# Finer widths, a one-tile loop body and single weight buffers in the expert stage of a small vision-transformer block

## The edit

The four widths 128, 152, 192 and 224 become seven: 128, 144, 160, 176, 192, 208 and 224. The loop body of the expert stage on TensorE holds one tile in place of two, in a nested loop. Each weight matrix has one buffer in place of two; it is loaded in four pieces of 256 KB, each as soon as the product with the same piece of the tile before is done. Expert 1's weights are no longer loaded during the attention. The transpose of the next tile's rows and of the last tile's result always stand at the same place. At the dispatch one and two products on constants ("I") stand ahead of and behind the last chunk's product.

```diff
@@ -49,7 +49,7 @@
 FC = F // P
 CAP = 224
 CR = CAP // 2
-WIDTHS = (128, 152, 192, CAP)
+WIDTHS = tuple(range(128, CAP + 1, 16))
 BLOCKS = -(-N // CAP)
 EROWS = -(-BLOCKS * CAP // 64) * 64
 EPS = 1e-5
@@ -78,6 +78,7 @@
 
 RANK_BANK = [7, 7, 2, 6, 7]
 COUNT_BANK = 3
+IDLE_BANK = 0
 PE_EXTRA = {
     (2, "a"): [("W", 0)],
     (3, "a"): [("X", 0)],
@@ -92,7 +93,7 @@
     (6, "b"): [("F", 3), ("R", 2)],
     (7, "a"): [("W", 3), ("K", 2)],
     (7, "b"): [("F", 1), ("X", 3), ("W", 4), ("R", 3), ("X", 4), ("D", 0), ("R", 4), ("D", 1), ("K", 3), ("D", 2),
-               ("K", 4), ("C", 4), ("D", 3), ("D", 4)],
+               ("K", 4), ("C", 4), ("D", 3), ("I", 1), ("D", 4), ("I", 2)],
 }
 ACT_EXTRA = {
     (3, "a"): [("X", 0)],
@@ -268,8 +269,8 @@
         past_sum = sb("past_sum", [1, E])
         width_of = sb("width_of", [1, E], I32)
 
-        wi_sb = sb("wi_sb", [P, 2, KD, F])
-        w2_sb = sb("w2_sb", [P, 2, FC, D])
+        wi_sb = sb("wi_sb", [P, KD, F])
+        w2_sb = sb("w2_sb", [P, FC, D])
         x_sb = sb("x_sb", [CR, 2, 2, DW])
         to = sb("to", [CR, 2, 2], I32)
         row_gate = sb("row_gate", [CR, 2])
@@ -290,8 +291,8 @@
         pos_ready = sem("pos_ready")
         const_in = sem("const_in")
         attn_in = sem("attn_in")
-        wi_in = [sem(f"wi_in{i}") for i in range(2)]
-        w2_in = [sem(f"w2_in{i}") for i in range(2)]
+        wi_in = [sem(f"wi_in{q}") for q in range(FC // 2)]
+        w2_in = [sem(f"w2_in{q}") for q in range(FC // 2)]
         cleared = sem("cleared")
         rows_ready = sem("rows_ready")
         const_ready = sem("const_ready")
@@ -392,41 +393,56 @@
             sp.wait_ge(cleared, 1)
             clear(expert_rows[:, 0:CAP, :], rows_ready)
 
-            def load_wi(e, i):
-                sp.dma_start(wi_sb[:, i, :, :],
-                             wi[bass.ds(e, 1), :, :].rearrange("a (k p) f -> p (a k) f", p=P)
-                             ).then_inc(wi_in[i], 16)
-
-            def load_w2(e, i):
-                sp.dma_start(w2_sb[:, i, :, :],
-                             w2[bass.ds(e, 1), :, :].rearrange("a (k p) d -> p (a k) d", p=P)).then_inc(w2_in[i], 16)
+            def load_wi(e, q):
+                own = slice(2 * q * P, 2 * (q + 1) * P)
+                sp.dma_start(wi_sb[:, :, own],
+                             wi[bass.ds(e, 1), :, own].rearrange("a (k p) f -> p (a k) f", p=P)
+                             ).then_inc(wi_in[q], 16)
+
+            def load_w2(e, q):
+                own = slice(2 * q * P, 2 * (q + 1) * P)
+                sp.dma_start(w2_sb[:, 2 * q:2 * q + 2, :],
+                             w2[bass.ds(e, 1), own, :].rearrange("a (k p) d -> p (a k) d", p=P)).then_inc(w2_in[q], 16)
 
             def load_x(row, i):
                 sp.dma_start(x_sb[:, i, :, :], rows[bass.ds(row, CAP), :].rearrange("(p r) d -> p r d", r=2)
                              ).then_inc(x_in[i], 16)
 
+            def next_wi(t, e):
+
+                for q in range(FC // 2):
+                    sp.wait_ge(up_done, FC // 2 * (t - 1) + q + 1)
+                    load_wi(e, q)
+
+            def next_w2(t, e):
+
+                for q in range(FC // 2):
+                    sp.wait_ge(down_done, FC // 2 * (t - 1) + q + 1)
+                    load_w2(e, q)
+
             def load_tile(t, i, row, e):
 
-                sp.wait_ge(up_done, FC // 2 * (t - 1))
-                load_wi(e, i)
                 sp.wait_ge(xT_done, t - 1)
                 sp.wait_ge(to_ready, t - 1)
                 load_x(row, i)
-                sp.wait_ge(down_done, t - 1)
-                load_w2(e, i)
-
-            for i in range(2):
-                load_wi(i, i)
-                load_w2(i, i)
+                next_wi(t, e)
+                next_w2(t, e)
+
+            for q in range(FC // 2):
+                load_wi(0, q)
+            for q in range(FC // 2):
+                load_w2(0, q)
 
             sp.dma_start(out[N:N + CAP, :].rearrange("(p r) d -> p r d", r=2), spare[:, :, 0:D]).then_inc(out_begun, 16)
             for c in range(NC):
                 n = rows_of(c)
                 sp.wait_ge(h2_ready, c + 1)
                 sp.dma_start(out[c * P:c * P + n, :], h[0:n, c, :]).then_inc(out_begun, 16)
+            next_wi(1, 1)
             sp.wait_ge(scattered, 16 * TOPK * NC)
-            for i in range(2):
-                load_x(i * EROWS, i)
+            load_x(EROWS, 1)
+            load_x(0, 0)
+            next_w2(1, 1)
             with sp.Fori(1, E // 2) as k:
                 for i in range(2):
                     t = 2 * k + i
@@ -911,11 +927,13 @@
                     dve.wait_ge(y_out, 32 * (t - 1))
                 if not (isinstance(t, int) and t == 0):
                     dve.wait_ge(y_ready, 2 * t)
+                if isinstance(t, int) and t == 0:
+                    dve.wait_ge(x_in[0], 16)
                 dve.tensor_copy(row_gate[:, :], x_sb[:, i, :, D + 1]).then_inc(gates_ready, 1)
                 dve.tensor_copy(to[:, i, :], x_sb[:, i, :, D].bitcast(I32)).then_inc(to_ready, 1)
 
             def result(t, i):
-                dve.wait_ge(down_done, t + 1)
+                dve.wait_ge(down_done, FC // 2 * (t + 1))
                 dve.tensor_copy(yT[:, :, :], ps[:, DOWN:DOWN + KD, 0:CAP]).then_inc(yT_ready, 1)
                 dve.wait_ge(yo_done, t + 1)
                 dve.wait_ge(gates_ready, t + 1)
@@ -1063,9 +1081,9 @@
 
             def extra(i, at):
                 for stage, c in PE_EXTRA.get((i, at), ()):
-                    if stage == "F":
+                    if stage in ("F", "I"):
                         for _ in range(c):
-                            dense(COUNT_BANK)
+                            dense(COUNT_BANK if stage == "F" else IDLE_BANK)
                         continue
                     n = rows_of(c)
                     bank = CHUNK_BANK[c]
@@ -1208,40 +1226,47 @@
                 up_to(len(WIDTHS) - 1)
 
 
-            def up(t, i, k, w):
+            def up(t, w):
 
                 def product(n):
-                    pe.wait_ge(wi_in[i], 16 * (k + 1))
                     pe.wait_ge(xT_ready, t + 2)
                     for q in range(FC // 2):
+                        pe.wait_ge(wi_in[q], 16 * (t + 1))
                         pe.wait_ge(hid_ready, FC // 2 * t + q + 1)
                         for f in (2 * q, 2 * q + 1):
                             dst = ps[:, UP + q, (f % 2) * CAP:(f % 2 + 1) * CAP].rearrange("p (r n) -> p r n", r=2)
                             for m in range(KD):
-                                mm = pe.matmul(dst[:, :, 0:n], wi_sb[:, i, m, f * P:(f + 1) * P],
+                                mm = pe.matmul(dst[:, :, 0:n], wi_sb[:, m, f * P:(f + 1) * P],
                                                x_T[:, m, :].rearrange("p (r n) -> p r n", r=2)[:, :, 0:n],
                                                start=(m == 0), stop=(m == KD - 1))
                         mm.then_inc(up_done, 1)
-                        if q == 1 and i == 1:
-                            result_T(t - 1)
 
                 by_width(w, product)
 
-            def down(t, i, k, w):
+            def next_rows_T(t, i, k, end):
+
+                with pe.If(i > 0):
+                    with pe.If(k < end // 2 - 1):
+                        rows_T(t + 1, 0, k + 1)
+                with pe.Else():
+                    rows_T(t + 1, 1, k)
+
+            def down(t, i, k, end, w):
 
                 def product(n):
-                    pe.wait_ge(w2_in[i], 16 * (k + 1))
                     for f in range(FC):
                         if f % 2 == 0:
+                            pe.wait_ge(w2_in[f // 2], 16 * (t + 1))
                             pe.wait_ge(hid_ready, FC // 2 * (t + 1) + f // 2 + 1)
-                        if f == FC - 2 and i == 0:
-                            rows_T(t + 1, 1, k)
+                        if f == FC - 2:
+                            next_rows_T(t, i, k, end)
                         for m in range(KD):
                             dst = ps[:, DOWN + m, 0:CAP].rearrange("p (r n) -> p r n", r=2)
-                            mm = pe.matmul(dst[:, :, 0:n], w2_sb[:, i, f, m * P:(m + 1) * P],
+                            mm = pe.matmul(dst[:, :, 0:n], w2_sb[:, f, m * P:(m + 1) * P],
                                            hidT[:, f, :].rearrange("p (r n) -> p r n", r=2)[:, :, 0:n],
                                            start=(f == 0), stop=(f == FC - 1))
-                    mm.then_inc(down_done, 1)
+                        if f % 2:
+                            mm.then_inc(down_done, 1)
 
                 by_width(w, product)
 
@@ -1256,16 +1281,13 @@
 
             def tiles(first, end, sized):
                 with pe.Fori(first // 2, end // 2) as k:
-                    w = width(2 * k) if sized else None
-                    up(2 * k, 0, k, w)
-                    with pe.If(k > first // 2):
-                        result_T(2 * k - 1)
```

(13 more changed lines are left out.)

## The computation

```python
h = tokens(x, W, b, cls_token, pos_embedding)            # 16 x 37 x 256
h = h + attention(layernorm(h), wq, wk, wv, wo)          # 16 heads, 4 key/value heads
xg = layernorm(h).reshape(8, 74, 256)                    # 8 groups of 74 tokens
logits = einsum('gth,he->gte', xg, w_router)             # 8 experts
probs = softmax(logits); idx = top_k(probs, 2)
dispatch = one_hot(position_of_token_in_expert, 128)     # nothing is dropped at 74 tokens in a group
combine = probs[..., None] * dispatch
expert_in = einsum('gth,gtec->gech', xg, dispatch)
hid = gelu(einsum('gech,ehf->gecf', expert_in, wi))      # wi: 8 x 256 x 1024
expert_out = einsum('gecf,efh->gech', hid, wo)           # wo: 8 x 1024 x 256
return h + einsum('gech,gtec->gth', expert_out, combine)
```

## Where the time went without the edit

| | before |
|---|---|
| median of 3 runs | 172.07 us (168.57 to 173.93) |
| the profiled execution | 168.3 us |
| its span in the trace | 166.5 us |
| TensorE matmul busy | 147.2 us (88%) |
| VectorE / ScalarE / GpSimd busy | 72.7 / 58.7 / 47.5 us |
| up products, L1221 | 40.9 us busy |
| down products, L1241 | 37.3 us busy |
| bytes moved by DMA | 28.59 MB, mean 172 GB/s |

### One profiled run, no edit

How to read it: one execution, slowest core, us unless ns; L and a number is a source line. 1 busy time by engine, 2 the same in 40 slices (tenths; PEclk the granted TensorE clock), 3 DMA queues, 4 the chain that set the end, 5 groups by cost and what they waited for, 6 DMA issues and landing times.

```text
span 166.5 us, 3107 instructions
## 1 busy us (share of the span) xinstructions
PE 147.2 (88%) x1071; PEld 132.5 (80%) x1072; DVE 72.7 (44%) x237; ACT 58.7 (35%) x121; POOL 47.5 (29%) x70
## 2 busy tenths in 40 slices
PE   5999899899998999789927999999999999999810
PEld 1887567798997778489917999998999999999700
DVE  2647698867899687670020210251122321231120
ACT  0303365453674742544201423425260343422000
POOL 3002210000407268773000330427006150427051
PEclk9999999999999999959996999999999999999975
DMA  5999999000102003032785079999979979442213
GB/s 171 360 365 401 389 381 343 29 0 4 33 4 98 32 0 118 6 123 58 235 287 166 4 258 273 309 200 297 301 240 275 274 217 300 152 53 28 28 11 48
DMA packets 19267, 28.59 MB, mean 172 GB/s; under 512 B 2255, under 2 KB 13972, under 8 KB 19252
## 3 DMA queue, kind: packets, MB, share of 16 engines
q1 hardware_dynamic: 15716, 24.44, 43.5%
q0 software_dynamic: 2528, 3.12, 10.8%
q10 hardware_dynamic: 1008, 0.82, 1.5%
HBM read 22.48 MB, written 5.91 MB: 171 GB/s over the span
## 4 chain that ended last, share of the span: by engine, by line
PE 68%; DVE 11%; issue 7%; POOL 6%; ACT 3%; POOLq 1%
PE ps L1221 24%; PE ps L1241 21%; PE ps L955 5%; PE ps L1051 4%; PE ps L1024 3%; PE ps L1254 2%; PE ps L973 2%; DVE stats L704 2%; PE ps L1185 2%; DVE prob L775 1%; DVE top L771 1%; ACT probT L591 1%; POOL rows L506 1%; POOL root L484 1%; POOLq L189 1%
## 5 line engine op out<-in xcount | busy, mean ns | idle before, releaser
L1221 PE MATMUL ps<-x_T,wi_sb 128*128 128x192 f32 (+2 forms) x256 | 40.9, 319 | 5.3 <-issue 4.5
L1221 PEld LDWEIGHTS ps<-x_T,wi_sb 128*128 128x128 f32 x256 | 38.8, 204 | 6.5 <-issue 5.3
L531 POOL DMA_INDIRECT out<-y_sb,to x16 | 23.5, 1469 | 63.0 <-DVE y_sb L923 60.6
L1241 PE MATMUL ps<-hidT,w_sb 128*128 128x192 f32 (+2 forms) x256 | 37.3, 301 | 0.3 <-ACT hidT L650 0.3
L650 ACT ACTIVATE hidT<-ps 128x448 f32<-128x448 f32 x32 | 17.4, 543 | 54.0 <-PE ps L1221 54.0
L1241 PEld LDWEIGHTS ps<-hidT,w_sb 128*128 128x128 f32 x256 | 35.5, 190 | 0.5 <-ACT hidT L650 0.5
L923 DVE TENSOR_SCALAR y_sb<-ps,row_gate 112x256 f32<-112x256 f32 x16 | 7.0, 479 | 28.0 <-PE ps L1254 28.0
L955 PE MATMUL ps<-w_tok_sb,patches_sb 128*128 128x256 f32 (+1 forms) x60 | 15.0, 403 | 0.0
L905 DVE COPY x_T<-ps 128x448 f32<-128x448 f32 x7 | 4.4, 624 | 21.3 <-PE ps L1185 21.3
L955 PEld LDWEIGHTS ps<-w_tok_sb,patches_sb 128*128 128x128 f32 (+1 forms) x60 | 11.2, 196 | 3.0 <-DMA w_tok_sb<-in_w_tok 0.8
L919 DVE COPY yT<-ps 128x448 f32<-128x448 f32 x8 | 5.0, 624 | 18.1 <-PE ps L1241 18.1
(11 more groups left out here) (126 smaller groups left out, 176.6 us busy)
## 6 DMA issues: line engine op xcount, KB each, us to landing
wi_sb<-in_wi SPq DMA_DIRECT2D x8, 1024.0 KB, 6.3
w_sb<-in_w SPq DMA_DIRECT2D x8, 1024.0 KB, 7.5
rows<-spare SPq DMA_DIRECT2D x1, 1904.0 KB, 11.0
x_sb<-rows SPq DMA_DIRECT2D x8, 238.0 KB, 3.9
patches_sb<-in_patches SPq DMA_DIRECT2D x6, 296.0 KB, 5.0
w_tok_sb<-in_w_tok ACTq DMA_DIRECT2D x6, 128.0 KB, 5.8
out<-h SPq DMA_DIRECT2D x4, 128.0 KB, 1.7
cst<-in_consts SPq DMA_DIRECT2D x1, 296.5 KB, 7.5
```

Source lines behind the costliest of these rows:

```text
L531: pool.indirect_dma_start(out=out, out_offset=bass.IndirectOffsetOnAxis(ap=to[:, i, r:r + 1], axis=0), in_=y_sb[:, i, r, :], in_offset=Non ...
L1221: mm = pe.matmul(dst[:, :, 0:n], wi_sb[:, i, m, f * P:(f + 1) * P], x_T[:, m, :].rearrange("p (r n) -> p r n", r=2)[:, :, 0:n], start=(m = ...
L1241: mm = pe.matmul(dst[:, :, 0:n], w2_sb[:, i, f, m * P:(m + 1) * P], hidT[:, f, :].rearrange("p (r n) -> p r n", r=2)[:, :, 0:n], start=(f ...
```

## Timing with the edit

Slower: a run takes 4.0% more time than it did.

The changed kernel takes 174.97 us (median of 4 runs, 173.79 to 175.66) beside 170.32 us for the kernel before: 1.040 times as long, 95% interval 1.035 to 1.046. It is slower, not faster. Such ratios are of the runs in the faster of two states in which these kernels run (about 168 us for the kernel before), while a median is of all its runs.

The account below looks back on a forecast made before the run. TensorE was taken to set the expert stage's end; 2.9 + 1.3 + 2.8 - 2.5 = 4.5 us off the median of 172.07 us gave about 167.5 us, with 160 to 176 us 8 times in 10.

Parts of the forecast that it names:

- The widths' gain of 2.9 us: Expert-stage products: finer widths save 2.5 us at the three 192-column tiles and about 0.4 us at the 152s.
- The hole at the first entry: Odd tile's first code entry: hole costs about 5.6 us; an already fetched loop body may avoid it, half counted, 2.8 us.
- The fillers' 1.3 us: First tile after the dispatch pause: starts at clock 0.54, losing about 1.3 us, which fillers in that pause should return.
- The single buffers' 2.5 us of stalls: Expert-stage weight loads: the next tile's 2 MB must land within one tile; loading takes 8.5 us, 2.5 us of stalls charged.
- The way to a slower kernel that the prediction named: Expert weights: 1 KB-row loads at 220 GB/s need about 11 us per tile, seven tiles wait; about 180 us.

## Looking back

### Why the prediction was wrong

The prediction was 167.5 us, faster, with a range of 160 to 176 us; the kernel took 174.97 us, inside a range wide enough to hold it, but 4% slower than before. **The main cause is the step from four widths to seven: with the four widths put back and all else of the change kept, the kernel took 167.0 us, 8.0 us less than the changed one.** The seven code blocks cost time in two ways: pauses at the choice, for which the prediction had no term, and a longer hole on the first pass, which it named and then counted as a gain. The products got shorter by less than half of what it had counted on.

- **The choice among the widths: the term that was missing.** A tile's width is found by comparing down a chain; the widths in use need 3 to 6 comparisons with seven blocks, where they needed 2 or 3 with four. The prediction counted products only, and had no term for this. In the trace TensorE's pauses ahead of the up products of tiles 3 to 8 went from 0.15 us to 5.40 us. With four widths in the same one-tile body they were 2.04 us, so 3.4 us come with the seven blocks and most of the rest with the body (1.7 us with four widths). With the same seven blocks chosen by a balanced tree of 2 or 3 comparisons the pauses of these tiles fell to 1.81 us, and the kernel took 169.74 us, 5.2 us less. A comparison was worth 0.2 to 0.4 us at the four tiles that had fewer of them by the tree and still paused; at the two tiles where the tree left no pause it was 0.07 and 0.15 us at least. A tile that has 3 comparisons in both kept its pause (0.52 and 0.41 us). The Trainium skill (page "Advanced Engine Details and Errata", section "Control Flow Timing") gives about 108 ns for a compare-and-branch. At those four tiles the runs show two to four times that for one level of the choice, and the measurement decides.
- **The widths' gain of 2.9 us: it was 1.2 us.** The prediction took the three tiles at 192 to be spread evenly over 160, 176 and 192. Two of them stay at 192 and one went to 176; two of the three tiles at 152 went to 144 and one to 160. Beside the run with the four widths put back, the tile at 176 took 0.8 us less for both products, those at 144 took 0.4 us less each, and the one at 160 took 0.5 us more: without pauses, tiles 2 to 8 took 65.93 us in place of 67.09 us. A mean over unknown counts was used as if it were a size; the counts decide. Nor did the 1.2 us show in the total: at full clock the kernel before needs 65.94 us for these tiles, so the rest of the change took 1.15 us back. What in it did so was not separated.
- **The hole at the first entry: half of 5.6 us was to be saved; it grew instead.** Before, TensorE stood 4.38 us between the first tile and the second and lost 1.89 us at half clock; after, it stood 5.30 us between up and down of the first tile, 0.46 us ahead of the second, and its first down product took 3.04 us longer, most of it at 0.51 of the clock: 8.80 us in place of 6.27 us. The prediction did name the danger, that the first jump from up to down passes over more code, and then set it off against the gain. That step failed: with four widths the one-tile body has no such hole, with seven it has one of 5.3 us. That it is a wait for code on the first pass was shown by moving one block in the kernel with the tree: with the 192-column blocks of up and down side by side, the hole between them went away, and 4.12 us appeared ahead of the up product, where six blocks then had to be passed. One packet came on the instruction queue in each of these holes. That kernel took 176.18 us, mostly because a second hole of 3.41 us came ahead of the second tile, whose up product then took 2.4 us longer than with the tree alone. The Trainium skill says (page "Runtime: NRT & Kernel Launch", section "Instruction fetch mechanics") that a taken branch to a target outside the current window of two pages forces a fetch of that page before the engine can go on. On the first pass this case agrees. On the later passes it does not: the changed kernel's first pass brought four packets from 75 to 92 us, and then none came on that queue to 160 us, though every tile branched back over all 14 blocks; there the measurement decides.
- **The fillers' 1.3 us: the size is near.** The first up product went from 7.14 to 5.48 us, 1.66 us less, as its clock went from about half to full. It also began 0.83 us later, so about 0.8 us was left. Of this late start 0.55 us are a longer pause between the copy of the tile's rows and the product (0.34 us before, 0.89 us after); with four widths and the two-tile body put back and the fillers kept it was 0.46 us, so little of it is the fillers' own. No run leaves the fillers out alone, so that it was they who kept the clock up is not shown by itself.
- **The single buffers' 2.5 us of stalls: none came.** In the changed kernel no product waits for weights; a piece of 256 KB landed in a median of 3.5 us (up weights) and 4.2 us (down weights), with most of a tile's time to do it in. With four widths and two-tile body put back, so that in the main single buffers and fillers were left of the change, the kernel took 0.993 of the time before (0.985 to 1.000). The way to a slower kernel that the prediction named, loads at 220 GB/s that starve the products, is therefore not what happened; no row shows that rate as a limit, and in the kernel before a stretch of 4.3 us in which 746 of 916 packets were under 2 KB moved 286 GB/s. The prediction set 8.5 us of loading against the narrowest tile's time; the seven later tiles took 9.8 us on average in the kernel before, so that the loads had room.

The sum by the traces, against the kernel before, is then -0.8 us at the first tile's start and up product, +2.5 us at the first hole, +4.5 us of pauses at tiles 3 to 8 (5.40 us in place of 0.15 us ahead of up products and one wait of 0.71 us behind one), and 0 for the tiles' own work (1.2 us off by the widths, as much put on by the rest): the 6.2 us by which the last down product ends later.

What stays open: how much of the pauses that remain in the one-tile body comes from the branch inside the down product, and how much from the ends of its two loops. With the tree 1.68 of 1.81 us stand ahead of tiles 3, 5 and 7, where the outer loop goes on, which points to the loops but does not prove it.

### What to carry to other kernels

A run-time choice among code blocks has two prices beside the product it shortens: comparisons ahead of the first product of a pass, and unused code that the first pass must go past. Price both from the trace before adding blocks: look at the "issue" pauses ahead of the first product of a pass, and at the holes of the first pass over each block; choose by a balanced tree, which took 5.2 us off here. Fewer blocks cost less on both counts: the changed kernel with its four old widths had the lowest median of all, 167.0 us. A padded-width gain has to be worked out for the widths that the tiles really have.

### What the runs showed of the hardware that was not expected

- A loop of 14 blocks (two times seven products) ran with no code brought on TensorE's instruction queue from 92 to 160 us. The kernel before, with 16 blocks, brought none from 102.5 us, when its first pass had ended, to 159 us. A loop of 28 blocks brought 35 packets from 85 to 236 us, TensorE stood about 60 us on "issue", and the kernel took 244.07 us. So the limit lies between 16 and 28 blocks of these products; no run lies between them.
- The same weights in four times as many transfers, with 26,178 packets in place of 19,267 in the whole run and a DMA share of 0.82 from 89 to 163.5 us, held up no product.
